# A four-tap convolution moved partly from TensorE to VectorE and ScalarE in a state-space layer

### What is the reference?

```python
x = x + attn(layernorm(x))     # 16 sequences of 512 tokens, 128 features
x = x + ffn(layernorm(x))      # shared expert and 2 of 8 routed experts
x = x + ssm(layernorm(x))      # the change acts here
x = x + ffn(layernorm(x))
...
zxbcdt = u @ in_proj_w.T                     # z 256, xBC 512, dt 32 columns
xp = jnp.pad(xBC, ((0, 0), (3, 0), (0, 0)))
acc = conv_b
for k in range(4):                           # causal convolution along the tokens, one filter per channel
    acc = acc + xp[:, k:k + l, :] * conv_w[:, k]
xBC = silu(acc)                              # channels 0-255: x; 256-383: B; 384-511: C
y = _ssd_chunked(x * dt, A * dt, B, C, 32)   # 32 heads, 16 chunks of 32 tokens
return (layernorm(y) * ln_w * silu(z)) @ out_proj_w.T
```

### What was edited?

For blocks 0 and 1 the projection is done once, with the weights of x unfolded (three matmuls per block, at groups 0 and 4). ScalarE multiplies the bank by the last tap's weight and adds the bias (`last_tap`, after groups 1 and 5); VectorE adds the other three taps to it with three scalar-tensor-tensor operations that read the bank at shifted columns (`conv`, block 0 before `mix` 3, block 1 after the last scan); ScalarE then applies SiLU in SBUF. B and C stay as they were. The folding and splitting of weights shrinks to match. The diff, cut to its core (in the prologue of batch 0 the same three steps stand in the same order):

```diff
-                last = pe.matmul(o, wx_h[:, k, c], l, start=False, stop=(back == TAPS - 1))
-                if back == TAPS - 1:
+                stop = q < CX or back == TAPS - 1
+                last = pe.matmul(o, wx_h[:, k, c], l, start=False, stop=stop)
+                if stop:
                     last.then_inc(s["xbc_mm"], 1)
...
-                        in_proj(b + 1, 1 - par, g // TAPS, g % TAPS)
+                        if g % TAPS == 0:
+                            in_proj(b + 1, 1 - par, g // TAPS, 0)
...
+            def conv(b, q):
+                p = bank[4 + q]
+                dve.wait_ge(s["act_x"], b * X_STEPS + q + 1)
+                for back in range(1, TAPS):
+                    n = (b * CX + q) * (TAPS - 1) + back
+                    if back > 1:
+                        dve.wait_ge(s["conv_add"], n - 1)
+                    dve.scalar_tensor_tensor(out=x_t[:, q, back:L], in0=p[:, 0:L - back],
+                                             scalar=conv_c[:, q, TAPS - 1 - back:TAPS - back], in1=x_t[:, q, back:L],
+                                             op0=ALU.mult, op1=ALU.add).then_inc(s["conv_add"], 1)
...
                     ln_stats_vector(dve, SEQS + b + 2, b + 2)
+                if left:
+                    conv(b + 1, 0)
                 mix(b, 3)
...
                 scan(b, 3)
+                if left:
+                    conv(b + 1, 1)
                 if left > 1:
                     shift_vector(dve, b + 2)
...
+            def last_tap(b, q):
+                act.wait_ge(s["xbc_mm"], b * XB + q + 1)
+                if has_before(b):
+                    act.wait_ge(s["xturn_mm"], b)
+                act.activation(x_t[:, q, :], bank[4 + q][:, :], ACT.Identity, bias=conv_b[:, q:q + 1],
+                               scale=conv_c[:, q, TAPS - 1:TAPS]).then_inc(s["act_x"], 1)
+
             def silu_x(b, q):
-                act.wait_ge(s["xbc_mm"], b * XB + q + 1)
-                act.activation(x_t[:, q, :], bank[4 + q][:, :], ACT.Silu, bias=conv_b[:, q:q + 1]).then_inc(s["act_x"], 1)
+                if q < CX:
+                    act.wait_ge(s["conv_add"], (b * CX + q + 1) * (TAPS - 1))
+                    act.activation(x_t[:, q, :], x_t[:, q, :], ACT.Silu).then_inc(s["act_x"], 1)
+                else:
+                    act.wait_ge(s["xbc_mm"], b * XB + q + 1)
+                    act.activation(x_t[:, q, :], bank[4 + q][:, :], ACT.Silu,
+                                   bias=conv_b[:, q:q + 1]).then_inc(s["act_x"], 1)
...
                         fill_out(b, 2 * g - 3)
+                    if left and g % TAPS == 1:
+                        last_tap(b + 1, g // TAPS)
```

More of the change, by code:

```diff
@@ L39 @@
 XB = (DI + 2 * NS) // P
+CX = DI // P
 SG = NH // CT
@@ L245, in program @@
         conv_b = sb("conv_b", [P, XB])
+        conv_c = sb("conv_c", [P, CX, TAPS])
         dt_bias = sb("dt_bias", [P, NH])
@@ L289, in program @@
             "o_mm stored "
-            "m_loaded m_const m_fold m_hi m_split m_zeroed m_sel ln_shift xbc_mm act_x z_mm z_done tot_mm "
+            "m_loaded m_const m_fold m_split m_zeroed m_sel ln_shift xbc_mm conv_add act_x z_mm z_done tot_mm "
             "dec_mm row_mm cumt_mm xturn_mm cb_mm bturn_mm e_done row_hi row_lo tot_done cumt_hi cumt_lo cb_done b_done dt_in "
@@ L1408, in ssm_weights_gpsimd @@
             pool.wait_ge(s["m_loaded"], 16 * N_M)
-            pool.tensor_tensor(wx_tap[:, :, :], wx_tap[:, :, :],
-                               wx_st[:, :].rearrange("p (c o) -> p c o", o=1).to_broadcast([P, XB * P, TAPS]),
+            pool.tensor_tensor(wx_tap[:, DI:, :], wx_tap[:, DI:, :],
+                               wx_st[:, DI:].rearrange("p (c o) -> p c o", o=1).to_broadcast([P, XB * P - DI, TAPS]),
                                ALU.mult).then_inc(s["m_fold"], 1)
@@ L1423, in ssm_weights_gpsimd @@
             pool.wait_ge(s["m_const"], 3)
-            pool.wait_ge(s["m_hi"], 1)
+            pool.wait_ge(s["m_fold"], 2)
+            pool.tensor_tensor(wx_l[:, TAPS - 1, 0:DI], wx_st[:, 0:DI], wx_h[:, TAPS - 1, 0:DI], ALU.subtract)
             for k in range(TAPS):
-                pool.tensor_tensor(wx_l[:, k, :], wx_tap[:, :, k], wx_h[:, k, :], ALU.subtract)
+                pool.tensor_tensor(wx_l[:, k, DI:], wx_tap[:, DI:, k], wx_h[:, k, DI:], ALU.subtract)
             pool.tensor_tensor(wz_l[:, :], wz_st[:, :], wz_h[:, :], ALU.subtract).then_inc(s["m_split"], 1)
@@ L1431, in ssm_weights_scalar @@
             act.wait_ge(s["m_fold"], 1)
+            act.activation(wx_h[:, TAPS - 1, 0:DI], wx_st[:, 0:DI], ACT.Copy)
             for k in range(TAPS):
-                act.activation(wx_h[:, k, :], wx_tap[:, :, k], ACT.Copy)
-            act.activation(wz_h[:, :], wz_st[:, :], ACT.Copy).then_inc(s["m_hi"], 1)
+                act.activation(wx_h[:, k, DI:], wx_tap[:, DI:, k], ACT.Copy)
+            act.activation(wz_h[:, :], wz_st[:, :], ACT.Copy).then_inc(s["m_fold"], 1)
         def ffn_tensor(pe, f, ph):
@@ L1546, in program @@
         DT_STEPS = 20
+        X_STEPS = XB + CX
         FILLS = NC // 2
@@ L1585, in sums @@
                 pe.wait_ge(s["a_done"], b + 1)
-                pe.wait_ge(s["act_x"], b * XB + 2)
+                pe.wait_ge(s["act_x"], b * X_STEPS + CX + 2)
                 for c in range(CT):
@@ L1619, in b_and_c @@
             def b_and_c(b):
-                pe.wait_ge(s["act_x"], b * XB + XB)
+                pe.wait_ge(s["act_x"], b * X_STEPS + X_STEPS)
                 for ch in range(NC):
@@ L1744, in batch @@
                 if left > 1:
-                    pe.wait_ge(s["act_x"], (b + 1) * XB + 3)
+                    pe.wait_ge(s["act_x"], (b + 1) * X_STEPS + CX + 3)
                     ln_turn_wide(b + 2)
@@ L1753, in ssm_tensor @@
             for q in range(XB):
-                for back in range(TAPS):
+                for back in range(1 if q < CX else TAPS):
                     in_proj(0, 0, q, back)
-            pe.wait_ge(s["act_x"], 3)
+            pe.wait_ge(s["act_x"], CX + 3)
             ln_turn_wide(1)
@@ L1914, in ssm_vector @@
             dt_in(0)
+            for q in range(CX):
+                conv(0, q)
             shift_vector(dve, 1)
@@ L2056, in ssm_scalar @@
             ln_hi_wide(0, 0)
+            for q in range(CX):
+                last_tap(0, q)
             exp_dt(0)
@@ L2168, in ssm_gpsimd @@
             y_power(SEQS - 1)
-        N_M = 9
+        N_M = 10
         def ssm_sync(sp, ph):
@@ L2180, in ssm_sync @@
                 (w_out[:, :, :], w["out_wT"].rearrange("(q p) d -> p q d", p=P)),
-                (wx_tap[:, :, :].rearrange("p c k -> p (c k)"),
-                 w["conv_w"].rearrange("(o c) k -> o (c k)", o=1).to_broadcast([P, XB * P * TAPS])),
+                (wx_tap[:, DI:, :].rearrange("p c k -> p (c k)"),
+                 w["conv_w"][DI:, :].rearrange("(o c) k -> o (c k)", o=1).to_broadcast([P, (XB * P - DI) * TAPS])),
+                (conv_c[:, :, :], w["conv_w"][0:DI, :].rearrange("(q p) k -> p q k", p=P)),
                 (conv_b[:, :], w["conv_b"]),
```

### What does the profiler show before the change?

The page is one execution under the profiler, slowest core; times in us unless marked ns, Lnnn a source line. Parts: engine busy times, 40 slices in busy tenths (PEclk is TensorE's granted clock), DMA queues, the critical chain, the costliest instruction groups (busy, mean ns, idle before and its releaser), DMA issues.

```text
span 2951.7 us, 62050 instructions
## 1 busy us (share of the span) xinstructions
PE 2496.5 (85%) x21968; PEld 1816.2 (62%) x21968; DVE 1981.5 (67%) x5809; ACT 1471.7 (50%) x2778; POOL 1298.0 (44%) x1816
## 2 busy tenths in 40 slices
PE   4999999999999789678856899999999969868881
PEld 3665566556555478566644666666666658756671
DVE  4888888887887477645555565666666567745556
ACT  1555555555555455344433465555565545524440
POOL 0455444554554376645543232423242226735551
PEclk9999999999999866589977898998989866669995
DMA  7434333333443011122231000000000001112225
GB/s 158 63 49 63 56 56 56 58 54 56 59 63 45 24 43 41 42 66 71 70 109 43 1 2 2 2 2 2 2 2 2 2 14 40 44 52 71 69 71 180
DMA packets 118421, 140.68 MB, mean 48 GB/s; under 512 B 21452, under 2 KB 79953, under 8 KB 118000
## 3 DMA queue, kind: packets, MB, share of 16 engines
q1 hardware_dynamic: 101232, 102.68, 18.7%
q0 software_dynamic: 16896, 34.12, 3.4%
HBM read 45.85 MB, written 40.54 MB: 29 GB/s over the span
## 4 chain that ended last, share of the span: by engine, by line
PE 42%; DVE 22%; issue 10%; POOL 8%; another core or an unknown queue 8%; ACT 6%; DMA 1%; SPq 1%; DVEq 0%; POOLq 0%; ACTq 0%
DVE state L1846 3%; PE psum L1655 3%; POOL probs_t L562 3%; POOL acc L568 3%; PE psum L476 3%; DVE x_sb L1393 2%; PE psum L582 2%; PE psum L543 2%; PE psum L1703 2%; PE psum L653 2%; DVE psum L485 2%; PE psum L1207 2%; PE psum L1219 2%; PE psum L1572 2%
## 5 line engine op out<-in xcount | busy, mean ns | idle before, releaser
L485 DVE CUSTOM_DVE_ANT_0 psum<-psum,causal 128x512 f32<-128x512 f32 (+3 forms) x1024 | 481.7, 512 | 145.6 <-PE psum L476 142.4
L553 ACT ACTIVATE probs_t<-psum 128x512 f32<-128x512 f32 (+1 forms) x768 | 388.5, 523 | 355.7 <-PE psum L543 355.1
L562 POOL TENSOR_SCALAR_AFFINE_SELECT probs_t<-probs_t 128x256 f32<-128x256 f32 x512 | 190.6, 408 | 451.8 <-ACT probs_t L553 451.8
L1328 POOL DMA_INDIRECT y_tok<-yb,xb x272 | 266.3, 979 | 278.2 <-DVE yb L1303 208.9
L476 PE MATMUL psum<-ls,qs 96*128 96x512 f32 (+3 forms) x1024 | 322.3, 357 | 10.1 <-DVE mx_raw L485 6.4
L996 POOL DMA_INDIRECT x_slot<-pay,pos_i x256 | 254.8, 995 | 137.2 <-issue 78.8
L543 PE MATMUL psum<-qs,ls 98*128 98x512 f32 (+3 forms) x1024 | 310.5, 347 | 4.3 <-ACT probs_t L553 2.1
L476 PEld LDWEIGHTS psum<-ls,qs 96*128 96x128 f32 x1024 | 181.3, 193 | 185.1 <-issue 86.6
L2071 POOL TENSOR_SCALAR dt_r<-dt_v 128x128 f32<-128x128 f32 x16 | 9.2, 577 | 453.3 <-DVE dt_v L1767 453.3
L1219 PE MATMUL psum<-w_d,ht_h 128*128 x544 | 145.2, 344 | 68.1 <-DVE yb L1303 65.4
L543 PEld LDWEIGHTS psum<-qs,ls 98*128 98x128 f32 x1024 | 176.7, 190 | 42.3 <-ACT probs_t L553 29.3
(11 more groups left out here) (336 smaller groups left out, 7014.3 us busy)
## 6 DMA issues: line engine op xcount, KB each, us to landing
qs<-q_h SPq DMA_DIRECT2D x96, 256.0 KB, 5.4
xb<-x_slot SPq DMA_DIRECT2D x272, 66.0 KB
y<-y_tok SPq DMA_DIRECT2D x32, 512.0 KB, 3.6
qs<-q_l SPq DMA_DIRECT2D x48, 256.0 KB, 5.7
qs<-r_h SPq DMA_DIRECT2D x32, 256.0 KB, 6.2
y_tok<-yb,xb POOLq DMA_INDIRECT x272
x_sb<-in_x SPq DMA_DIRECT2D x16, 256.0 KB, 5.4
qs<-r_l SPq DMA_DIRECT2D x16, 256.0 KB, 5.7
```

Source lines behind the costliest of these rows:

```text
L485: last = dve.tensor_tensor_reduce(out=bank[n % 3][:, at:at + w_q], in0=bank[n % 3][:, at:at + w_q], in1=causal[:, L - w_q:L], scale=1.0, s ...
L553: act.activation(probs_t[:, i % 2, h % HG, UNIT_AT[k]:UNIT_AT[k] + UNIT_COLS[k]], bank[3 + m % 2][:, 0:UNIT_COLS[k]], ACT.Exp).then_inc(s[ ...
L562: last = pool.affine_select(out=p[:, :, at:at + P], in_=p[:, :, at:at + P], compare_op=ALU.is_ge, fill=0.0, base=0, pattern=[[0, 2], [1, P ...
L1328: pool.indirect_dma_start(out=y_tok[f][:, :], out_offset=bass.IndirectOffsetOnAxis(ap=xb[:, j2, k, D:D + 1].bitcast(I32), axis=0), in_=yb[ ...
```

### How long did it take before?

| | |
|---|---|
| time, median of three runs | 2933.1 us (2929.93 to 2951.84) |
| the profiled execution: its time, its span | 2953.53 us, 2951.7 us |
| mean granted TensorE clock over the span | 0.887 of full speed |
| busy share: TensorE, VectorE, ScalarE, GpSimd | 85%, 67%, 50%, 44% |
| state-space stage, 1545 to 2375 us, TensorE busy | 742.13 of 830 us |
| one batch at full clock, 1927 to 1977 us: TensorE, VectorE, ScalarE busy | 45.70, 36.29, 29.69 of 50 us |

### What did the forecast say?

TensorE was taken as busiest, but groups 2 to 5 at full clock as paced by fills and ScalarE's copies. About 2933 - 25 + 10 = 2918 us, put at 2926 us for possibly less granted clock; range 2890 to 2968 us.

### Faster or slower?

Run time went up by 1.9%.

The changed kernel takes 2996.61 us (median of ten runs, 2993.4 to 3001.05), the kernel before 2941.52 us (median of ten runs, 2929.93 to 2951.84): a ratio of 1.0189 (95% interval 1.017 to 1.0208), 55 us slower. The profiled execution took 2993.65 us, its span is 2991.9 us, its mean granted TensorE clock 0.863 (0.887 before). The profiled execution of the kernel before took 2953.53 us, 12 us above its median, so the two profiles show only 40 of the 55 us.

What follows compares the result with a forecast made beforehand.

Steps and rivals of the forecast that it cites:

- At full clock the matmuls are worth about nothing in groups 2 to 5: Groups 2 to 5 at full clock: fills wait on ScalarE's copies, the projection fits that wait, removal gains about nothing.
- At the lower clock they are worth 1.58 us a group, 3.2 us a batch: Groups 2 and 3 at the lower clock: three projection matmuls take 1.58 us of the chain, 3.2 us per batch gained.
- Half of the batches have slow groups, so 25 us are gained: State-space batches: an estimated half have slow groups, so 8 x 3.2 = 25 us are gained.
- Block 1's additions: VectorE, three operations ahead of the norm's shift: about 2.0 us, 1.2 us slack, 0.8 us per full-clock batch, 10 us total.
- The other added operations fall into slack: Block 0's three VectorE operations fall into slack ahead of the scans; ScalarE's two extra passes fit its waits for TensorE.
- The strongest way to the other side: Longer TensorE gaps bring the lower clock into nearly every batch, near 2980 us; slower by over 1% had chance 0.25.

### Why was the prediction wrong?

A batch is one of the 16 sequences of the state-space stage, and has eight head groups. In groups 2 to 5 eight matmuls at a time, the fills, write chunk states to PSUM banks that ScalarE copies out. The 18 matmuls that the change takes out of each batch are six sets of three, in groups 1 to 3 and 5 to 7.

The main cause of the 55 us: these 18 matmuls had kept TensorE's clock up. With them out of the kernel before and nothing added (three of the four taps of x are then missing), the time rose from 2944.7 to 2977.59 us, by 33 us, the mean clock of the 15 batches fell from 0.91 to 0.78, and every batch had a low stretch. With them put back into the changed kernel, as idle work, the time fell from 2996.61 to 2956.78 us, by 40 us, and the clock rose from 0.82 to 0.94. The 12 us by which that kernel is above the kernel before (ratio 1.0057, 1.0026 to 1.0088) are the smaller cause: the operations added on VectorE and ScalarE.

Point by point:

- *At full clock the matmuls are worth about nothing in groups 2 to 5.* Right. The loop of fills and ScalarE's copies took 3.25 us a group with them. Without them, in batches whose groups ran at full clock, it took 3.17 us (in the kernel with the three of group 1 put back) and 3.18 to 3.26 us (with none put back); TensorE then waits up to 0.8 us for ScalarE.
- *At the lower clock they are worth 1.58 us a group, 3.2 us a batch.* Right in size: in slow batches the fills followed at 5.7 us before and at 4.17 us after.
- *Half of the batches have slow groups, so 25 us are gained.* This is the step that failed. It took the share of slow batches from the kernel before, as if it did not depend on the matmuls, and set only 8 us aside (2918 to 2926 us) for a lower clock. Before, 6 of the 15 batches ran at full clock and took 45.8 us, the other nine 51.8 us on average; after, all 15 are slow, at 774.02 / 15 = 51.6 us. So a slow batch gained 0.2 us, and a fast one lost 5.8 us: 6 x 5.8 - 9 x 0.2 = 33 us, the growth of the 15 batches in the two profiles. Of the 3.2 us a slow batch there is so little left as it is at the lower clock for longer (279 / 15 = 18.6 us a batch after, 133 / 9 = 14.8 us before) and waits for the late additions.
- *Block 1's additions (the taps of the second 128 channels of x, ahead of the norm on VectorE) add about 0.8 us to a full-clock batch, 10 us in all.* About right in size: with all 18 matmuls put back all the added operations cost 12 us; TensorE's waits for the output addition behind these three, 0.7 us in each of 14 batches, come to 9.6 us. The three took 2.29 us and not 2.0. With them moved behind the output addition the changed kernel took 2986.1 us, 10.5 us less, which is not clear of noise. The way was only half seen: the prediction named the norm, the table load and the gate's SiLU; the projection of C also waits for the output addition, and both ways end together at the state matmuls.
- *The other added operations fall into slack.* No run contradicts it, and none shows it by itself. VectorE is busy 531.23 us instead of 469.59 us in the 15 batches, but a batch with all the added operations, three of the matmuls put back and the groups at full clock took 46.6 us against 45.8 before, a short low stretch included.
- *The strongest way to the other side, the lower clock in nearly every batch, near 2980 us.* This is what happened. It stood 47 us above the 2933 us that the prediction started from, the measured change is 55 us. It lay outside the stated range, which ended at 2968 us, and all ways to be slower by over 1% together had a chance of 0.25.

The Trainium skill, in "TensorE: Matmul & The Clock Gate", section "HAM oscillation — how this bites in real kernels", tells of a kernel whose TensorE waits for a transfer in every round of its loop and starts each round at the lower clock. The trace agrees in part: in the changed kernel the clock falls at least once in each of the 15 batches, but 8 to 11 us into the batch, and the waits are for ScalarE and VectorE, 3.04 us at the longest. By the Trainium skill, same page, section "Terms", the penalty is about the throttled time x (1 - granted share), here half of the low time. A batch of the changed kernel gives 2 x 0.13 x 50.72 = 13.2 us low in 50.72 us, and one with the three matmuls of group 1 put back 2 x 0.04 x 46.63 = 3.7 us low in 46.63 us, so the estimate by that rule is (13.2 - 3.7) / 2 = 4.7 us; the two batches differ by 4.1 us.

What stays open is which gap brings the clock down. The wait ahead of group 2 does not decide it by its length: in the kernel before it was 2.09 us in a batch that then ran low and 2.07 us in one that stayed at full clock. In the changed kernel 2.77 us were followed by the lower clock; with only block 1's additions moved, one batch of 15 ran its groups at full clock after the same 2.77 us. Nor does any one place of the matmuls decide it: with those of groups 1 to 3 put back alone the kernel took 2997.35 us, with those of groups 5 to 7 alone 2987.14 us, with those of group 1 alone 2969.59 us. In these three the clock of the 15 batches was 0.85, 0.83 and 0.84; only all 18 together brought it to 0.94.

### What carries over to other kernels?

In this kernel TensorE's work had two prices: the time it takes, and what its absence does to the clock of everything that is left. So where the granted clock is below 1 in a stage, ask for both. Before taking dense matmuls off TensorE, look at single rounds of the loop and not at the mean: if fast and slow rounds take turns, as 45.8 and 53.1 us did here, ask first whether the fast ones would survive; a run with the matmuls simply left out tells it (here it was 33 us slower). And matmuls that fit into a wait for another engine may save nothing by going, as at full clock here (3.25 us a group with them, 3.17 us without): look at what releases the matmul behind them (here ScalarE's copies, 0.06 us ahead).

### What was not expected of the hardware?

- TensorE can be busy longer with less to do: in the kernel before it was busy for 686.97 us in 15 batches with 9482 matmuls, and with the 18 of each batch left out for 707.83 us with 9212, as the mean clock there fell from 0.91 to 0.78.
- How long the clock stays low depends on the work as well as whether it falls. With all 18 matmuls put back into the changed kernel the clock fell in every batch, too, but the 15 batches had about 88 us at the lower level, against 279 us without the matmuls and 133 us before.
- A single wait of the same length ended both ways: after 2.08 us the groups ran at full clock in a batch of the kernel with group 1 put back, after 2.07 us at the lower clock in the next.
